# Sums gathered by adding transfers, scans and final part in one block: a graph network on one Trainium2 core

## Chip, core and metric

The kernel runs on one core of a Trainium2 chip. The metric is the device time of one execution in microseconds; the changed kernel is compared with the one before by the median of its runs.

## What is computed

Two graph layers on N = 12500 nodes with 64 features and E = 200000 edges, sorted by target (`dst`). The first is an attention layer, the second a message-passing layer with two small networks and batch norms. The part that matters here is the second:

```python
h = relu(layernorm(x))
out = concat([h[src], edge_attr], axis=1)            # 200000 x 128
out = relu(bn(out @ W1a + b1a, g1a, be1a)) @ W2a + b2a
out = segment_sum(out, dst, num_segments=12500)
out = concat([h, out], axis=1)
return x + relu(bn(out @ W1b + b1b, g1b, be1b)) @ W2b + b2b
```

`bn` takes mean and variance over all edges (first) or all nodes (second), so each product is finished before what follows it can be scaled.

## The kernel before

Edges are cut into C = 98 chunks of 2048 (CE). Nodes are padded to NP = 12544 and cut into NG = 14 groups of GP = 896 (G = 7 columns of 128). The kernel is a row of blocks; at the end of each block all engines meet. Each engine's instructions are written out by hand in its own order, and semaphores order them against each other.

*Attention stage* (to about 2187 us): not touched.

*Edge stage* (2187 to about 4180 us, lines 1002 to 1295). For each chunk GpSimd gathers 16 times 128 rows of `h1_table` (L278, through `gather`), TensorE transposes (L1113), multiplies by `w1a` (L1122, L1125, and L1135 for the even rows), ACT copies out of PSUM (L1205, L1210), VectorE takes statistics (L1279) and copies even rows (L1272), SP stores z and even rows to DRAM. GpSimd may overwrite a gathered chunk once its transposes are done (`s_t`). Beside it, the node side of the last network, z1 = W1b_top^T h, is made for the 14 groups in `h_part`: SP loads a group (L1040), TensorE transposes (L1097) and multiplies (L1103), ACT copies to one of two buffers `z1_part` (L1190), SP stores it to `z1_store` in DRAM (L1046). Four groups (AHEAD) are made ahead of chunk 0, the others one in each turn. VectorE begins the stage by adding b2b to all of `x_sb` (L1237), SP stores that to `x1_nodes` (L1057) behind the four `h_part`s.

*Scan stage* (lines 1361 to 1527). A chunk's z is loaded (L975), rectified by ACT (L1415), added in pairs (L1480) and scanned along the edges by VectorE (L1487; a mask row broadcast by TensorE, L1445, restarts it at each node), transposed by TensorE (L1457), copied by ACT (L1422) and stored (L1373) into the first halves of z's rows. GpSimd first gathers the rows of the even table for all 98 columns (L1402) into `even_rows_n`; in the turns 10 to 23 VectorE scales, shifts and selects them, a group a turn (L1501 to L1505), and signals `s_evens`. As soon as enough chunks are copied (`need_i`, against `s_uc`), GpSimd gathers the running sums of a node group (L1357, `sum_gathers`) into `got_sums`, which lies over `x_sb` and `h_sb`. Group 13 needs the last chunk and is gathered in the next block.

*Final part* (lines 1555 to 1677). VectorE adds `even_rows_n` and `got_sums` for a group (L1617), TensorE transposes (L1566), ACT copies (L1597), TensorE multiplies by `w_sum` (L1574), VectorE adds z1 (L1624), which SP has loaded into `big` in four pieces (L1659), and takes statistics (L1627). `norm_of` makes scale and shift (L985 to L998, L1601), ACT rectifies a group (L1607), TensorE multiplies by `w2b` (L1585), VectorE adds the residual rows (L1651), which SP has loaded back from `x1_nodes` (L1661), and SP stores the result (L1669).

Of the kernel before, what the change touches and what calls it, by code (L numbers as in the profile page):

```python
# [61 lines left out]
def build(  # L62
# [66 lines left out]
    with ctx:  # L129
# [18 lines left out]
        z1_store = dram("z1_store", [P, NP])  # L148
# [70 lines left out]
        got_sums = nodes[:, 0:NP].rearrange("p (i d) -> p i d", d=HID)  # L219
# [721 lines left out]
        s_xb = sem("s_xb")  # L941
# [3 lines left out]
        s_hzs = sems("s_hzs")  # L945
# [8 lines left out]
        z1_part = [late[:, STAGING + (1 + b) * GP:STAGING + (2 + b) * GP] for b in range(2)]  # L954
        assert STAGING + 3 * GP <= NP and NG - AHEAD < C // 2
# [46 lines left out]
        with nc.Block() as blk:  # L1002
# [14 lines left out]
            def _(sp):  # L1017
# [25 lines left out]
                def store_h(g):  # L1043
                    b, n = h_buffer(g)
                    sp.wait_ge(s_hzc, g + 1)
                    sp.dma_start(z1_store.rearrange("f (g n) -> g f n", n=GP)[g], z1_part[b]).then_inc(s_hzs[b], 16)  # L1046
# [5 lines left out]
                for g in range(AHEAD):  # L1052
                    if g + 2 <= AHEAD:
                        load_h(g + 2)
                    store_h(g)
                sp.wait_ge(s_xb, 1)
                sp.dma_start(x1_nodes.rearrange("(p i) d -> p i d", i=NC), x_sb).then_inc(s_byp, 16)  # L1057
                def turn(t, left=0):
                    load(t * 2 + 1, 1, t * Q)
                    if left:  # L1060
                        store_h(t + (AHEAD - 1))
                        if left > 1:
                            load_h(t + AHEAD)
# [3 lines left out]
                turn(0)  # L1067
                with sp.Fori(1, NG - AHEAD) as t:
                    turn(t, left=2)
                turn(NG - AHEAD, left=1)  # L1070
                with sp.Fori(NG - AHEAD + 1, C // 2 - 1) as t:
                    turn(t)
# [14 lines left out]
                sp.wait_ge(s_byp, 48)  # L1087
                sp.wait_ge(s_hzs[0], 16 * (NG - 2))
                sp.wait_ge(s_hzs[1], 32)
# [82 lines left out]
            def _(act):  # L1172
# [9 lines left out]
                def h_part(g, following):  # L1182
                    b, n = h_buffer(g)
# [5 lines left out]
                    freed(act, s_hzs[b], n * 16)  # L1189
                    nc.scalar.copy(z1_part[b].rearrange("f (k n) -> f k n", k=2),  # L1190
# [5 lines left out]
                for g in range(AHEAD):  # L1196
                    h_part(g, g + 2 if g + 2 <= AHEAD else None)

                def turn(t, left=0):
                    if left:  # L1200
                        h_part(t + (AHEAD - 1), t + AHEAD if left > 1 else None)
# [24 lines left out]
                with act.Fori(1, NG - AHEAD) as t:  # L1226
# [8 lines left out]
            def _(dve):  # L1235

                nc.vector.tensor_tensor(x_sb[:, :, :], x_sb[:, :, :],  # L1237
# [464 lines left out]
```

## Time and profile before

| | us |
|---|---|
| median of 3 runs (lowest, highest) | 4785.51 (4783.43, 4793.38) |
| the profiled execution | 4781.14 |
| its span | 4779.4 |
| TensorE, VectorE, ACT, GpSimd busy | 2696.3, 2268.7, 1618.1, 3282.9 |
| mean granted TensorE clock | 0.715 of full speed |

The granted clock has two levels: 1.00 is 2.4 GHz and 0.50 is 1.2 GHz. Busy shares are averages over stages with different limits, so they don't say what a change in one stage is worth. POOL is GpSimd, DVE is VectorE, PE and PEld are TensorE's products and weight loads, SPq is SP's queue. A released wait stands behind a row as [idle us <- what released it].

### The profile page before, as it was taken

To read this page: it belongs to the slowest core of one execution; us is meant where nothing else is said; L and a number is where in the kernel's file an instruction comes from. 1 tells how busy PE (TensorE), PEld (TensorE's weight loads), DVE (VectorE), ACT (ScalarE), POOL (GpSimd) and SP (SyncE) were. 2 spreads that over 40 slices of the span, in tenths; PEclk is the share of its full clock that TensorE was granted. 3 is DMA by queue.
4 is the path that set the end of the run, shared out by engine and by line. 5 is a ranking of instruction groups with operands and counts; after the bars stand their busy time and mean duration, and the time that the engine had idled before them with its cause. 6 is when DMAs were issued, how large, how long until landed. Compare 5 with 4: busy or idle time off the path is not lost. (4 is left out here: it accounts for less than half of the span.)

```text
span 4779.4 us, 51273 instructions
## 1 busy us (share of the span) xinstructions
PE 2696.3 (56%) x13018; PEld 1767.6 (37%) x13018; DVE 2268.7 (47%) x6967; ACT 1618.1 (34%) x3259; POOL 3282.9 (69%) x3445
## 2 busy tenths in 40 slices
PE   4444444444444444305778777777777777756666
PEld 3334434333443343302333333333333333333335
DVE  6666666666666666653222222222222222377884
ACT  4333222222222222322333333333333333366662
POOL 3777777777777777766777777777777777572240
PEclk7666666666666666656888888888888888855556
DMA  3222222222222222234555444444444444499983
GB/s 82 62 54 54 54 54 54 54 54 54 54 54 54 54 54 54 53 51 135 149 149 147 132 132 132 132 132 132 132 132 132 132 132 132 142 354 348 341 320 119
DMA packets 435139, 571.92 MB, mean 120 GB/s; under 512 B 309037, under 2 KB 313448, under 8 KB 409389
## 3 DMA queue, kind: packets, MB, share of 16 engines
q1 hardware_dynamic: 324988, 451.63, 29.3%
q0 software_dynamic: 109824, 120.01, 12.0%
q14 instruction: 16, 0.13, 0.0%
q8 instruction: 7, 0.11, 0.0%
q10 hardware_dynamic: 304, 0.03, 0.0%
HBM read 293.06 MB, written 278.35 MB: 120 GB/s over the span
## 5 line engine op out<-in xcount | busy, mean ns | idle before, releaser
L278 POOL DMA_INDIRECT work<-node_table,idx x1568 | 1485.2, 947 | 539.7 <-issue 465.6
L278 POOL DMA_INDIRECT big<-h_table,idx x1568 | 1483.1, 946 | 494.7 <-issue 472.3
L711 PE MATMUL banks<-tgt_n,big 128*128 128x98 f32 x3136 | 618.8, 389 | 901.5 <-ACT big L576 901.5
L1279 DVE BATCH_NORM_STATS2 work<-banks 128x512 f32 (+1 forms) x392 | 273.9, 699 | 1440.5 <-PE banks L1122 1440.5
L711 PEld LDWEIGHTS banks<-tgt_n,big 128*128 128x128 f32 x3136 | 602.5, 300 | 918.4 <-ACT big L576 918.4
L1210 ACT COPY big<-banks 128x512 f32<-128x512 f32 x392 | 405.0, 1033 | 794.3 <-PE banks L1126 792.4
L1113 PE MATMUL banks<-ident,big 128*128 128x128 f32 x1568 | 275.6, 318 | 455.5 <-DMA big<-h_table,idx 454.9
L660 DVE SCALAR_TENSOR_TENSOR work<-work,expo 128x65 f32<-128x65 f32 x1568 | 453.6, 289 | 74.9 <-ACT work L587 1.7
L582 ACT ACTIVATE expo<-expd 128x32 f32<-128x32 f32 x98 | 22.5, 229 | 1365.5 <-DVE expd L648 1365.5
L1122 PE MATMUL banks<-big,w1a 128*128 128x512 f32 x784 | 453.8, 663 | 18.1 <-ACT big L1205 18.1
L631 DVE CUSTOM_DVE_ANT_0 big<-banks,big 128x98 f32<-128x98 f32 x1568 | 289.0, 255 | 299.3 <-PE banks L711 299.2
L1125 PE MATMUL banks<-big,w1a 128*128 128x512 f32 x784 | 423.2, 623 | 0.0
L1113 PEld LDWEIGHTS banks<-ident,big 128*128 128x128 f32 x1568 | 206.2, 161 | 558.0 <-issue 532.5
L1205 ACT COPY big<-banks 128x512 f32<-128x512 f32 x392 | 237.9, 607 | 501.0 <-PE banks L1113 498.7
L599 DVE TENSOR_TENSOR big<-banks,late 128x2048 bf16<-128x2048 f32 x196 | 389.9, 2029 | 0.1
L587 ACT ACTIVATE work<-work,expo 128x64 f32<-128x64 f32 x1568 | 384.6, 334 | 0.0
L1357 POOL DMA_INDIRECT nodes<-z_rows_d,sum_i x98 | 111.0, 1133 | 252.5 <-ACT work L1422 217.6
L1135 PE MATMUL banks<-w1a,big 128*128 128x128 f32 x1568 | 259.3, 288 | 0.0
L1125 PEld LDWEIGHTS banks<-big,w1a 128*128 128x128 f32 x784 | 161.2, 206 | 211.8 <-issue 188.4
L1135 PEld LDWEIGHTS banks<-w1a,big 128*128 128x128 f32 x1568 | 205.2, 191 | 87.4 <-issue 87.4
L705 PE MATMUL banks<-big 128*128 128x98 bf16 x1568 | 106.2, 231 | 232.6 <-DVE counts L635 232.6
L1126 PE MATMUL banks<-late,ones_row 1*128 1x256 bf16 x392 | 237.2, 605 | 0.0
(237 smaller groups left out, 3118.0 us busy)
## 6 DMA issues: line engine op xcount, KB each, us to landing
z_rows_d<-big SPq DMA_DIRECT2D x98, 1024.0 KB, 4.1
big<-z_rows_d SPq DMA_DIRECT2D x98, 1024.0 KB
att_sums<-work SPq DMA_DIRECT2D x98, 528.0 KB
even_table<-work SPq DMA_DIRECT2D x98, 512.0 KB, 5.8
z_rows_d<-work SPq DMA_DIRECT2D x98, 512.0 KB, 5.5
big<-in_edge_attr_dram SPq DMA_DIRECT2D x97, 512.0 KB
work<-node_table,idx POOLq DMA_INDIRECT x1568
big<-h_table,idx POOLq DMA_INDIRECT x1568
```

The costliest lines, as they stand in the source:

```text
L278: nc.gpsimd.indirect_dma_start(tile, None, table_, bass.IndirectOffsetOnAxis(ap=idx[b][:, i:i + 1], axis=0)).then_inc(signal, 16)
L587: last = nc.scalar.activation(rows[b][:, j, 0:D], rows[b][:, j, 0:D], ACT.Copy, scale=expo[b][:, 1, j:j + 1])
L599: last = nc.vector.tensor_tensor(tile, count_ps[:, 0:width].unsqueeze(1).broadcast_to([P, J, width]), wide(number[:, columns], J, width), ...
L631: last = nc.vector.tensor_tensor_reduce(picked[:, j, :], scores_of(j), hot_lo[b][:, j, :], 1.0, 0.0, ALU.mult, ALU.add, accum_out=tgt_e[b] ...
L660: ins = nc.vector.scalar_tensor_tensor(sums[b][:, j, 0:WR], last, expo[b][:, 0, j:j + 1], rows[b][:, j, :], ALU.mult, ALU.add)
L711: last = nc.tensor.matmul(scores_of(j), hot_t[:, j * P:(j + 1) * P], tgt_n[:, :], start=True, stop=True)
L1113: last = nc.tensor.transpose(bank[q % 2][:, k * P:(k + 1) * P], edge_in[b][:, 4 * q + k, :], ident[:, :])
L1122: nc.tensor.matmul(bank[2 + q % 2][:, :], w1a[:, :], edges, start=True, stop=True).then_inc(s_z[b], 1)
L1125: nc.tensor.matmul(bank[4 + q % 2][:, :], w1a[:, :], edges, start=True, stop=False)
L1135: last = nc.tensor.matmul(bank[6 + q // 2][:, k * P:(k + 1) * P], edge_t[b][:, j * P:(j + 1) * P], w1a[:, :], start=True, stop=True)
L1210: nc.scalar.copy(z_sb[b].rearrange("f (p j) -> f j p", j=J)[:, 4 * q:4 * q + 4, :], bank[4 + q % 2][:, :].rearrange("f (j p) -> f j p", p= ...
L1279: nc.vector.bn_stats(bn[:, n(q)], bank[2 + q % 2][:, :]).then_inc(s_zb[b], 1)
```

## The change

1. The sum gathers add to `even_rows_n` in the transfer (`compute_op=ALU.add`); `got_sums` and L1617 go. Each group's gathers also wait for its even rows (`s_evens`).
2. The final part joins the block of the scans on all engines, and its loops are unrolled. TensorE's first node group waits for the gathers of groups 0 to 11 (`s_nrow[0]`), the last two for theirs. Gathers of group 13 are issued in the same loop as the others.
3. z1 of groups 0 to 6 (KEPT) is copied to `z1_kept`, over `h_sb`, and stays; groups 7 to 13 are stored in DRAM through one buffer, and loaded in one transfer behind the last store of the scans.
4. `x_sb` is stored to `x1_nodes` at the start of the edge stage, ahead of `load_h(2)` to `load_h(4)`, and loaded back in the node order as soon as it has landed; it stays on chip. b2b is added in the final part, a group at a time.

```diff
-        got_sums = nodes[:, 0:NP].rearrange("p (i d) -> p i d", d=HID)
...
-        z1_part = [late[:, STAGING + (1 + b) * GP:STAGING + (2 + b) * GP] for b in range(2)]
+        z1_part = late[:, STAGING + GP:STAGING + 2 * GP]
+        KEPT = NG // 2
+        z1_kept = nodes[:, NC * D:NC * D + KEPT * GP]
...
                 load_h(0)
                 load_h(1)
                 load(0, 0, 0)
-                for g in range(AHEAD):
-                    if g + 2 <= AHEAD:
-                        load_h(g + 2)
-                    store_h(g)
-                sp.wait_ge(s_xb, 1)
                 sp.dma_start(x1_nodes.rearrange("(p i) d -> p i d", i=NC), x_sb).then_inc(s_byp, 16)
-                def turn(t, left=0):
+                for g in range(2, AHEAD + 1):
+                    load_h(g)
+                sp.wait_ge(s_byp, 48)
+                sp.dma_start(x_sb.rearrange("p (g r) d -> p g r d", r=G),
+                             x1_nodes.rearrange("(g p r) d -> p g r d", p=P, r=G)).then_inc(s_xr, 16)
+                def turn(t, left=0, stored=True):
...
                     act.wait_ge(s_hz, g + 1)
-                    freed(act, s_hzs[b], n * 16)
-                    nc.scalar.copy(z1_part[b].rearrange("f (k n) -> f k n", k=2),
+                    if kept:
+                        z1 = z1_kept[:, bass.ds(g * GP, GP)]
+                    else:
+                        z1 = z1_part
+                        freed(act, s_hzs, (g - KEPT) * 16)
+                    nc.scalar.copy(z1.rearrange("f (k n) -> f k n", k=2),
...
-                nc.vector.tensor_tensor(x_sb[:, :, :], x_sb[:, :, :],
-                                        b2b_rows[:, :].unsqueeze(1).broadcast_to([P, NC, D]), ALU.add).then_inc(s_xb, 1)
...
-                nc.gpsimd.indirect_dma_start(got_sums[:, i, :], None, z_rows_d,
-                                             bass.IndirectOffsetOnAxis(ap=sum_i[:, i:i + 1], axis=0)
-                                             ).then_inc(s_nrow[max(0, g - (NG - 3))], 16)
+                nc.gpsimd.indirect_dma_start(even_rows_n[:, i, :], None, z_rows_d,
+                                             bass.IndirectOffsetOnAxis(ap=sum_i[:, i:i + 1], axis=0),
+                                             compute_op=ALU.add).then_inc(s_nrow[max(0, g - (NG - 3))], 16)
...
+                sp.wait_ge(s_add, C)
+                sp.dma_start(big[:, 0:(NG - KEPT) * GP], z1_store).then_inc(s_xr, 16)
                 for b in range(2):
                     sp.wait_ge(s_us[b], 16 * (C // 2))
                 sp.sem_inc(s_uc, 2)
...
-                for g in range(NG - 1):
+                for g in range(NG):
                     stored = nc.gpsimd.value_load(need_i[:, g:g + 1], min_val=3, max_val=C + 2)
-                    pool.wait_ge(s_zrs[1], 16 * (C // 2))
+                    pool.wait_ge(s_evens, g + 1)
                     pool.wait_ge(s_uc, stored)
                     sum_gathers(g)
...
+                def transposed(g):
+                    b = g % 2
+                    if g == 0:
+                        pe.wait_ge(s_nrow[0], 16 * G * (NG - 2))
+                    elif g >= NG - 2:
+                        pe.wait_ge(s_nrow[g - (NG - 3)], 16 * G)
+                    freed(pe, s_ntd, max(0, g - 1))
+                    for i in range(G):
+                        last = nc.tensor.transpose(banks[:, 2 * b * B + i * P:2 * b * B + (i + 1) * P],
+                                                   even_rows_n[:, g * G + i, :], ident[:, :])
+                    last.then_inc(s_nt, 1)
...
+                transposed(0)
+                for g in range(NG):
+                    if g + 1 < NG:
+                        transposed(g + 1)
+                    multiplied(g)
...
+                for g in range(NG):
+                    if g == KEPT:
+                        dve.wait_ge(s_xr, 32)
+                    dve.wait_ge(s_nz, g + 1)
+                    z1_halves = z1_of(g).rearrange("f (k n) -> f k n", k=2)
+                    nc.vector.tensor_tensor(z1_halves, product_banks(g % 2), z1_halves, ALU.add).then_inc(s_nzc, 1)
...
+                for g in range(NG):
+                    here = x_sb[:, g * G:(g + 1) * G, :]
+                    V(nc.vector.tensor_tensor(here, here, b2b_rows[:, :].unsqueeze(1).broadcast_to([P, G, D]), ALU.add))
+                    dve.wait_ge(s_no, g + 1)
+                    nc.vector.tensor_tensor(here, bank[6 + g % 2][:, 0:G * D].rearrange("p (i d) -> p i d", d=D),
+                                            here, ALU.add).then_inc(s_noc, 1)
```

## Rows read from the trace of the kernel before

**Rows 1.** Busy us by stage (x instructions): PE, PEld, DVE, ACT, POOL, then clock, DMA, GB/s

```profile
2190.00:4151.00 1961.00, 1469.67 (x5194) 724.60 (x5194) 406.04 (x608) 627.91 (x912) 1482.73 (x1568) 0.85 0.50 136
...
4688.00:4727.00 39.00, 30.73 (x133) 16.92 (x131) 38.16 (x50) 10.86 (x12) 0.00 (x0) 1.00 0.34 126
4734.00:4776.00 42.00, 41.98 (x196) 41.79 (x196) 8.12 (x13) 14.42 (x13) 0.00 (x0) 0.50 0.19 71
```

**Rows 2.** The same view of L1487 alone: DVE busy, clock, DMA share, GB/s

```profile
4190.00:4320.00 130.00, 64.25 (x28) 0.50 0.99 367
4390.00:4650.00 260.00, 126.59 (x54) 0.50 0.94 339
```

**Rows 3.** Timeline (start, us, instruction) around the end of the scans

```profile
4639.35 0.94 POOL L1357 DMA_INDIRECT nodes<-z_rows_d,sum_i  x1 [9.71 <-ACT work L1422]
...
4656.24 1.97 PE L1457 MATMUL banks<-ident,big 128*128 128x128 f32 x8 [0.51 <-DVE big L1487]
4657.62 0.94 POOL L1357 DMA_INDIRECT nodes<-z_rows_d,sum_i  x1 [8.74 <-ACT work L1422]
...
4673.90 1.09 DVE L1617 TENSOR_TENSOR work<-late,nodes 128x896 f32<-128x896 f32 x1 [17.72 <-PEq L1361]
...
4682.36 1.07 POOL L1357 DMA_INDIRECT nodes<-z_rows_d,sum_i  x1 [0.30 <-issue]
```

**Rows 4.** The chain that ended last: start, us, what

```profile
4673.80 7.70 DMA big<-z_store
...
4693.90 1.01 DVE big L1624
...
4728.41 1.16 DVE work L1627 x2
...
4733.94 42.06 PE banks L1585 x196
```

**Rows 5.** Gathers of L1357, ns and landing; below, queue 0 from 4180 to 4660 us

```profile
L1357 POOL DMA_INDIRECT nodes<-z_rows_d,sum_i x98: 938/945/1869, 4331.8 to 4682.4; - x98
...
DMA to landing us min/median/max: 2.4/5.8/7.9
...
q0 software_dynamic: 5852, 12.00, 8.5%
```

**Rows 6.** Timeline of PE: one node group at 0.50, one at 1.00

```profile
4682.67 1.76 PE L1566 MATMUL banks<-ident,work 128*128 128x128 f32 x7 [5.86 <-DVE work L1617]
4684.22 3.19 PE L1574 MATMUL banks<-work,w_sum 128*128 128x448 f32 x4
...
4722.58 0.98 PE L1566 MATMUL banks<-ident,work 128*128 128x128 f32 x7 [0.61 <-DVE work L1617]
4723.40 3.17 PE L1574 MATMUL banks<-work,w_sum 128*128 128x448 f32 x8
```

**Rows 7.** As rows 1, shorter stretches, for the clock

```profile
4686.00:4688.00 2.00, 2.00 (x8) 1.07 (x8) 0.55 (x1) 0.00 (x0) 0.00 (x0) 0.59 1.02 408
...
4729.00:4731.00 2.00, 0.00 (x0) 0.00 (x0) 1.86 (x6) 0.00 (x0) 0.00 (x0) 0.50 0.00 0
2194.00:2217.00 23.00, 19.04 (x45) 10.48 (x44) 6.29 (x27) 6.63 (x10) 17.52 (x18) 0.50 0.51 139
```

**Rows 8.** Timeline at the start of the edge stage, DVE and POOL

```profile
2187.93 6.69 DVE L1237 TENSOR_TENSOR nodes<-nodes,b2b_rows 128x6272 f32<-128x6272 f32 x1 [1.26 <-PEq L764]
...
2190.76 4.67 POOL L278 DMA_INDIRECT big<-h_table,idx  x1 [17.19 <-DMA h_table<-nodes]
```

**Rows 9.** Timeline of SP, PE and POOL in the first turn of the edge stage

```profile
2195.37 0.55 SPq L1040 DMA_DIRECT2D work<-h_table  x1
...
2219.76 10.91 SPq L1022 DMA_DIRECT2D late<-pen_rows  x1
...
2225.03 0.66 PE L1113 MATMUL banks<-ident,big 128*128 128x128 f32 x4
...
2234.47 0.94 POOL L278 DMA_INDIRECT big<-h_table,idx  x1 [0.30 <-issue]
```

More of the change, by code:

```diff
@@ L1066, in turn @@
                     store(t * 2 + 1, 1, t)
[L1067 to L1068 removed]
+                turn(0, stored=False)
+                with sp.Fori(1, KEPT - AHEAD + 1) as t:
+                    turn(t, left=2, stored=False)
+                with sp.Fori(KEPT - AHEAD + 1, NG - AHEAD) as t:
                     turn(t, left=2)
@@ L1225, in _ @@
                 turn(0)
-                with act.Fori(1, NG - AHEAD) as t:
+                with act.Fori(1, KEPT - AHEAD + 1) as t:
+                    turn(t, left=2, kept=True)
+                turn(KEPT - AHEAD + 1, left=2)
+                with act.Fori(KEPT - AHEAD + 2, NG - AHEAD) as t:
                     turn(t, left=2)
@@ L1395, in _, with rows_of @@
                 sp.sem_inc(s_uc, 2)
+                def rows_of(g):
+                    return out[g * P * G:(g + 1) * P * G, :].rearrange("(p r) d -> p r d", r=G)
+                for g in range(NG - 1):
+                    sp.wait_ge(s_noc, g + 1)
+                    sp.dma_start(rows_of(g), x_sb[:, g * G:(g + 1) * G, :]).then_inc(s_out, 16)
+                sp.wait_ge(s_noc, NG)
+                first, whole = (NG - 1) * P * G, (N - (NG - 1) * P * G) // G
+                for lo, hi in ((0, whole // 16 * 16), (whole // 16 * 16, whole)):
+                    sp.dma_start(out[first + lo * G:first + hi * G, :].rearrange("(p r) d -> p r d", r=G),
+                                 x_sb[lo:hi, NC - G:NC, :]).then_inc(s_out, 16)
+                sp.dma_start(out[first + whole * G:N, :].rearrange("(o r) d -> o r d", o=1),
+                             x_sb[whole:whole + 1, NC - G:NC - G + (N - first) % G, :]).then_inc(s_out, 16)
+                sp.wait_ge(s_out, 16 * (NG + 2))
             @blk.gpsimd
@@ L1644, in _ @@
                 dve.wait_ge(s_nzb, NG)
                 norm_of(dve, s_sd2, bn2, N, NP, vecs[:, 4:5], vecs[:, 5:6], s_bn2, False)
-                dve.wait_ge(s_byg, 64)
-                def turn(t):
-                    for b in range(2):
-                        here = cols(t, b, G)
-                        dve.wait_ge(s_no, group(t, b))
-                        nc.vector.tensor_tensor(x_sb[:, here, :], bank[6 + b][:, 0:G * D].rearrange("p (i d) -> p i d", d=D),
-                                                x_sb[:, here, :], ALU.add).then_inc(s_noc, 1)
```

190 lines of the change are left out of this document (59 added, 131 removed).

## The prediction

> **What bounds the kernel now.** I read the table by stage first, then the chain of waits, then the timeline around its links. The table [rows 1] says what the granted TensorE clock and GpSimd do in each stage. In the edge stage GpSimd is busy 1482.7 us of 1961 with 1568 gathers, and the rest is a gap of 0.30 us after each (0.95 + 0.30 = 1.25 us a gather): GpSimd's issuing is the stage. In the node part TensorE is at 2.4 GHz (1.00), in the last part at 1.2 GHz (0.50) and without a pause.
>
> The scan stage advances one chunk per 4.8 us, whatever the DMA engines do: the scan's busy time, 64.25 us at 2.34 us a scan, makes 27 scans in 130 us, a share of 0.99 of the DMA engines beside it; later it is 54 scans in 260 us at 0.94 [rows 2]. GpSimd was gathering at full rate in the first of these and in bursts in the second, so the loop over ACT, VectorE and TensorE sets the pace.
>
> Then comes the part that this change is about. TensorE's last transposes of the scans end at 4658.2; VectorE's next instruction starts at 4673.9, after 17.7 us idle, released at the block's end; GpSimd's gathers of group 12 begin at 4657.6 and the one of group 13, the last, at 4682.4, because those seven stand in the next block [rows 3]. The chain [rows 4] shows what follows: 7.7 us for the first piece of z1, then one node group after another on VectorE, 1.09 for L1617 [rows 3], 1.01 for L1624 and 1.16 for L1627, 3.2 us with what overlaps and the gaps, ending at 4729.6; then the normalization, and 42.1 us of products by w2b from 4733.9.
>
> **The change, part by part.** All sums are made against the profiled execution: 4781.1 us, span 4779.4, so 1.7 us lie outside the span. The median of the three runs is 4785.5; I add the difference to it.
>
> *One block, no L1617, z1 at hand.* The adding gathers leave the sum in even_rows_n, and TensorE may start the node groups at 4658.2: it asks for groups 0 to 11 only, whose last seven gathers begin at 4639.4 [rows 3] and land at most 7.9 us after their issue [rows 5]: 4639.4 + 7 x 1.25 + 7.9 = 4656.1. z1 of groups 0 to 6 is on chip. That of groups 7 to 13 is loaded behind the last store, at about 4660; 1.8 MB of it took 7.7 us before [rows 4], so 3.2 MB take 14 at most and are there by 4674, and group 7 needs it near 4680. VectorE's group is now 1.01 + 1.16 = 2.2 us, so TensorE becomes the bound. Its group, from the timeline [rows 6]: at 1.2 GHz the seven transposes 1.55 us (start to start) and the two products 3.19, together 4.74; at 2.4 GHz 0.82 and 3.17 / 2 = 1.59, together 2.41.
>
> So the clock is the term to settle. The scan stage runs at 0.50. Before, after a wait, TensorE worked without a gap from 4682.67 at 0.50 and the clock rose between 4686 and 4688, some 5 us later; it had fallen again by 4729, 2 us after the last product, in the pause of the normalization [rows 1, 6, 7]. In the changed kernel nothing makes TensorE wait from 4656.2 on, as each copy out of PSUM hides behind the product of the group before. I take 5 us at 1.2 GHz, with bounds 0 and 10: 5 / 4.74 = 1.05 groups, then 12.95 x 2.41 = 31.2, the last product ending at 4658.2 + 36.2 = 4694.4. VectorE needs 1.01 + 1.16 + 0.1 more, then as before 4733.94 - 4729.57 = 4.4 us of normalization and first rectifying [rows 4]: the w2b products start at 4701.1 where they started at 4733.9. **Gain 32.8.** The pause of TensorE is 6.7 us (7.4 before), so the clock falls again and the last part keeps its 42.1 us. Each us more or less at the low clock is worth 0.5 us: 30.4 to 35.3.
>
> *Group 13's supply.* The gathers of group 12 keep GpSimd until 4657.6 + 7 x 1.25 = 4666.4, group 13's, no longer held by the block's end, follow until 4675.2 and land by 4683. TensorE asks for them at 4694.4 - 2 x 1.59 - 0.82 = 4690.4: 7 us to spare. What the trace does not show is an adding gather. Plain gathers of 64 KB are 0.94 to 1.87 us on GpSimd and land in 2.4 to 7.9 us [rows 5]. I take the plain price for both. Cost 0 up to 1.7 us a gather.
>
> *Adding transfers beside the scans.* Queue 0 kept 16 engines busy for 8.5% of 480 us = 41 us in 184 gathers, 0.222 us each [rows 5]. If adding doubles that, a group of seven asks 7 x 0.444 = 3.1 us in 19 us, 16% of the engines; the gathers of even rows asked 0.222 / 1.25 = 18% for 130 us and did not slow the scans [rows 2]. Cost 0; bound if nothing hid it 84 x 0.222 = 18.6. Below nothing it cannot go, since no transfer is left out here. The new wait on s_evens only delays groups 0 to 2; nobody waits for them until 4658.
>
> *b2b moved.* L1237 goes from the start of the edge stage. It is VectorE's, where nothing waits for it but SP's x1 store; yet the first gather beside it took 4.67 us instead of 0.94 and ended at 2195.4, just after L1237, 2187.9 to 2194.6 [rows 8]. GpSimd never waits for data in the rest of the stage, so 3.7 us come off everything behind. **Gain 3.7**, bounds 0 and 3.7. The Trainium skill, "SBUF — State Buffer", Who interferes with whom, says that a VectorE instruction with two SBUF inputs contends with a GpSimd instruction that reads SBUF; L1237 has two, though one is a broadcast row. The row above is in keeping with it. At the end, fourteen additions of 448 elements, half of what L1617 had, return on VectorE, beside 42.1 / 14 = 3.0 us of TensorE a group: nothing.
>
> *Order on SP in the edge stage.* The x1 store now goes ahead of load_h(2) to load_h(4). In the trace the issue behind that store was held 10.9 us [rows 9]. It takes the place of the issue at 2195.4, so load_h(2) waits until about 2207 and, on landing, its transposes start some 3 us later than so far. The rest of TensorE's first work follows it, chunk 0's last transposes at 2228 to 2229 instead of 2225.0 to 2225.7; GpSimd asks for them at 2234.5 - 3.7 = 2230.8. Hidden, with 2 to 3 us to spare; without that cover up to 3 us of the 3.7 go. Reloading x_sb (3.2 MB, from about 2212) competes only with loads wanted after that. The seven z1 stores left out and the copies straight into z1_kept are beside GpSimd's stream: nothing. Unrolled code in place of loops: nothing.
>
> Sum: -32.8 - 3.7 = -36.5 us, so 4744.6 against 4781.1, and **4749 us** against the median.
>
> **The rivals.**
> 1. *The clock never rises* in the joined part. For it: in 23 us of node products at the start of the edge stage TensorE was busy 19.0 us, at 0.50 throughout [rows 7], and the w2b products are gapless and stay at 0.50 [rows 1]. Against: those use 65 of 128 rows or 64 output columns, and the very same transposes and products rose before. Then 14 x 4.74 = 66.4, end at 4724.6, products from 4731.3: gain 2.6 + 3.7, 4779 us. The Trainium skill, "TensorE: Matmul & The Clock Gate", Part 4, says that transposes don't count as busy for the clock in the way products do; by it this rival grows, as 1.55 of 4.74 us are transposes.
> 2. *Supply sets the end*: an adding gather costs GpSimd 2.5 us instead of 1.25. From 1.7 us on it decides: 4657.6 + 14 x 2.5 + 7.9 = 4700.5 for group 13, 10.8 late: 4760.
> 3. *Extra DMA traffic is paid in the scans*: the 18.6 us above, 4768. The Trainium skill, "DMA: Bandwidth & Descriptors", Rules for kernel authors, says that an accumulating transfer reads its destination and writes it later, which speaks for such extra traffic. For it in the trace: a share of 0.94 already; against: rows 2.
> 4. *Slower than before*: adding works row by row and holds the engines so long that the scans wait for their loads. It gives back the gain at 36.5 / 84 = 0.43 us more per gather (three times 0.222) and more; at six times, 84 x 5 x 0.222 = 93 us, 4842.
> 5. *The clock stays up* into the w2b products, halving them: 4728. Against: the pause is as long as the one in which it fell.
> That the change does nothing is excluded, as the end of the block at 4673.9 is gone in any case.
>
> **How the numbers follow.** Forecast 0.64; rival 1 0.08; rival 2 0.09; rival 3 0.09; rival 4 0.07; rival 5 0.03. The likeliest case has 4746 to 4754 by its own bounds (clock 2.4 either way, 3.7 of the first gather not got). The range 4742 to 4772 takes in rivals 2 and 3 and leaves 0.18 out. A measurement tells 0.2%, 9.6 us: faster is below 4776, the forecast, rivals 2, 3 and 5, 0.85; within 0.2% rival 1, 0.08; slower rival 4, 0.07.
>
> **What would show it.** Right: L1357's median near 0.95 us and group 13 landed before TensorE's last transposes; scans still 4.8 us a chunk after the first adding gather; the first gather of the edge stage near 1 us and all later starts 3.7 us earlier; TensorE without a wait between scans and node groups; the clock up within 10 us of their start; VectorE idle before L1624. Wrong: a scan period over 4.8 us in bursts, a pause of TensorE before groups 0, 12 or 13, a clock of 0.50 to 4725, GpSimd waiting at chunk 2.

## The result, and the profile after

The changed kernel takes 4746.1 us (median of 4 runs, 4744.6 to 4747.1) where the kernel before takes 4785.0 (4 runs, 4783.4 to 4793.4): a ratio of 0.9918, with a 95% interval of 0.9906 to 0.9930. It is faster by 38.9 us on the medians; the prediction had 4749 and the range 4742 to 4772. The two profiled executions are 4781.1 and 4744.6 us, with spans of 4779.4 and 4742.8: 36.6 us less inside the span. Two slow executions, 8681.5 us of the kernel with VectorE's addition and 11178.6 us of the kernel before, are left out of the medians below. All lines below are those of the changed kernel: L277 is the edge gather, L1361 the adding gather, L1574 the scan, L1506 the scans' last transposes, L1521 and L1533 the node transposes and their products, L1621 and L1624 VectorE's node addition and its statistics, L1547 the w2b products.

**Where the 36.6 us came from.** The timelines of PE, POOL and the chain, at three points of the kernel, answer to [rows 3, 4, 8]. First the start of the edge stage and its last gather (start, us, instruction):

```profile
2192.82 0.94 POOL L277 DMA_INDIRECT big<-h_table,idx  x1 [17.30 <-DMA h_table<-nodes]
...
4148.72 0.94 POOL L277 DMA_INDIRECT big<-h_table,idx  x1 [0.30 <-issue]
```

Then the last scan transposes, GpSimd's gathers of groups 12 and 13 (fourteen rows, the first and the last shown), the last node groups of TensorE, and the chain's link to w2b:

```profile
4655.28 1.97 PE L1506 MATMUL banks<-ident,big 128*128 128x128 f32 x8 [0.51 <-DVE big L1574]
...
4656.63 1.54 POOL L1361 DMA_INDIRECT late<-z_rows_d,sum_i  x1 [4.73 <-ACT work L1459]
...
4680.68 1.54 POOL L1361 DMA_INDIRECT late<-z_rows_d,sum_i  x1 [0.30 <-issue]
...
4683.81 0.93 PE L1521 MATMUL banks<-ident,late 128*128 128x128 f32 x7
4684.58 1.67 PE L1533 MATMUL banks<-work,w_sum 128*128 128x448 f32 x4
4686.08 0.93 PE L1521 MATMUL banks<-ident,late 128*128 128x128 f32 x7
4686.85 3.17 PE L1533 MATMUL banks<-work,w_sum 128*128 128x448 f32 x8
...
4697.39 42.06 PE banks L1547 x196
```

The first gather of the edge stage starts 2.1 us later than in the profile before (2192.82 against 2190.76). That is the attention stage, which the change leaves alone: over all kernels of this study the first gather began between 2190.3 and 2194.8. From first to last gather it is 1955.9 us, 1959.7 before: 3.8 less. From there to the scans' last transposes it is 506.6 us, 505.8 before: 0.8 more, as this stretch varies (506.1 to 507.6 in the kernels below that leave the scans as they are). So the scans' last transposes start at 4655.28 against 4656.24, 3.8 - 2.1 - 0.8 = 1.0 earlier but for rounding. From their end to the start of the w2b products it is 4697.39 - 4657.25 = 40.1 us, where it was 4733.94 - 4658.21 = 75.7: **35.6 us less**, and 1.0 + 35.6 is the 36.6 of the span. Behind that point nothing changed: 42.06 us of w2b products in both.

The table by stretch shows why the node part is short (columns as in [rows 1]):

```profile
4656.00:4658.00 2.00, 2.00 (x11) 2.00 (x10) 0.00 (x0) 0.66 (x1) 1.37 (x1) 0.50 0.65 262
4658.00:4660.00 2.00, 1.77 (x13) 1.35 (x12) 0.00 (x0) 1.80 (x3) 1.70 (x2) 0.97 0.60 158
4668.00:4690.00 22.00, 22.00 (x104) 13.85 (x102) 21.60 (x30) 8.15 (x9) 12.09 (x8) 1.00 0.42 80
4692.00:4694.00 2.00, 0.00 (x0) 0.00 (x0) 1.93 (x4) 0.00 (x0) 0.00 (x0) 0.57 0.00 0
4697.00:4740.00 43.00, 42.05 (x196) 41.89 (x196) 15.50 (x27) 14.86 (x14) 0.00 (x0) 0.50 0.19 70
```

TensorE does not wait between the scans and the node groups. The clock stands at 0.50 to 4658 and at 0.97 in the two microseconds after; from 4668 to 4690 TensorE is busy in every microsecond at 1.00. It falls at about 4692, in the pause of the normalization (4690.0 to 4697.4), and the last part runs at 0.50 as before.

**The adding gathers.** The answer on L1361 over its 98 gathers, and the page's row of queue 0:

```profile
L1361 POOL DMA_INDIRECT late<-z_rows_d,sum_i x98: 1536/1545/2388, 4394.3 to 4680.7; - x98
...
DMA to landing us min/median/max: 3.2/7.7/12.8
...
q0 software_dynamic: 120800, 120.01, 15.2%
```

They cost GpSimd 1.54 us each where plain ones cost 0.94 [rows 5], land in 7.7 us at the median where it was 5.8, and queue 0 holds 15.2% of the engines over the span where the page before has 12.0%: 0.152 x 4742.8 - 0.120 x 4779.4 = 147 us of 16 engines more, 1.5 us a gather. None of it reached the scans. From the last edge gather to their last transposes it is 506.6 us, and 507.4 in the same kernel with plain gathers, below. Their busy time is as before [rows 2], 28 scans (the 28th cut by the window's edge) in 130 us and 54 in 260 (the view of L1574 alone: DVE busy, clock, DMA share, GB/s):

```profile
4190.00:4320.00 130.00, 64.42 (x28) 0.50 0.98 366
4390.00:4650.00 260.00, 126.57 (x54) 0.50 1.02 340
```

**The start of the edge stage.** SP's timeline, which answers to [rows 9], and chunk 0's last transposes:

```profile
2196.72 0.37 SPq L1052 DMA_DIRECT2D x_nodes<-nodes  x1
2198.02 14.50 SPq L1041 DMA_DIRECT2D work<-h_table  x3
2212.56 0.65 SPq L1056 DMA_DIRECT2D nodes<-x_nodes  x1
...
2229.80 0.66 PE L1114 MATMUL banks<-ident,big 128*128 128x128 f32 x4
```

The issues behind the x1 store were held, 14.5 us for three, and chunk 0's transposes ended at 2230.5, 4.8 us later than before; 2.1 of the 4.8 are the later start of the stage. GpSimd asks for them at about 2232.8. It never waited: all of its idle time over the stage is the gap between issues, beside the wait before its first gather and nine gaps of 0.3 us that are put down to TensorE (the waits of POOL):

```profile
POOL big L277 <- issue: 474.8, 1558, 0.3
POOL big L277 <- DMA h_table<-nodes: 17.3, 1, 17.3
POOL big L277 <- PE banks L1114: 2.7, 9, 0.3
```

### The profile page after: what moved, and what is told of

The parts are those of the page before. It is cut to its first block and busy times, and to the rows that moved or that the text cites. A ratio compares the mean times of both kernels' runs of the same rounds, so it can differ in the third digit from the quotient of the medians.

```text
span 4742.8 us, 51087 instructions
## 1 busy us (share of the span) xinstructions
PE 2692.1 (57%) x13018; PEld 1764.9 (37%) x13018; DVE 2257.0 (48%) x6966; ACT 1618.5 (34%) x3259; POOL 3333.9 (70%) x3445
## 3 DMA queue, kind: packets, MB, share of 16 engines
q0 software_dynamic: 120800, 120.01, 15.2%
## 5 line engine op out<-in xcount | busy, mean ns | idle before, releaser
L277 POOL DMA_INDIRECT work<-node_table,idx x1568 | 1485.3, 947 | 540.2 <-issue 473.3
L277 POOL DMA_INDIRECT big<-h_table,idx x1568 | 1479.3, 943 | 494.8 <-issue 474.8
L1361 POOL DMA_INDIRECT late<-z_rows_d,sum_i x98 | 163.5, 1668 | 199.1 <-DVE late L1592 86.9
```

What stands on the lines that cost most here:

```text
L277: nc.gpsimd.indirect_dma_start(tile, None, table_, bass.IndirectOffsetOnAxis(ap=idx[b][:, i:i + 1], axis=0)).then_inc(signal, 16)
```

## The experiments

Ten kernels ran, in three sets on different chips. Ratios are to the kernel before as it was timed in the same set: a median of 4787.4 us for the first set (the kernel without L1237, plain gathers, two blocks, VectorE's addition), 4782.4 for the second (five kept groups, the two with nine products in the pause, 32 gathers more) and 4790.5 for the third (one operand, four products), where it had been 4785.0 beside the changed kernel. So a difference between medians of two sets holds some microseconds that are not the edit's. A kernel that was executed once has one time. Since the start of the edge stage and the length of the two long stages vary by a few microseconds between executions, the main measure of each is a stretch inside one trace: from the end of the scans' last transposes to the w2b products (75.7 us before, 40.1 after), or the first gather.

### L1237 away from the first gather

The kernel before, without the addition of b2:

```diff
-                sp.wait_ge(s_xb, 1)
                 sp.dma_start(x1_nodes.rearrange("(p i) d -> p i d", i=NC), x_sb).then_inc(s_byp, 16)
...
-                nc.vector.tensor_tensor(x_sb[:, :, :], x_sb[:, :, :],
-                                        b2b_rows[:, :].unsqueeze(1).broadcast_to([P, NC, D]), ALU.add).then_inc(s_xb, 1)
```

> The kernel before without L1237, the addition of b2b, and without SP's wait for it; b2b is left out of the result. Theory (the long VectorE addition holds up GpSimd's first gather of the edge stage): that gather falls from 4.67 us to about 0.94, and the stretch from its start to the start of the last gather of the stage from 1959.7 us to 1956.0; the time falls by 3.7 us, less than one look can tell. Rival (the gather is slow because it is the first of the block or because its table has just landed): 4.67 us and 1959.7 us stay.

```profile
2194.79 0.95 POOL L278 DMA_INDIRECT big<-h_table,idx  x1 [17.19 <-DMA h_table<-nodes]
```

The first gather takes 0.95 us in place of 4.67. The stretch from it to the last gather is 1957.9 us: 1.8 less than before, not 3.7. That stretch is not constant: over the executions in which the first gather is short it is 1955.9 to 1956.3 us in seven and 1957.9 to 1959.5 in four. The sums over all 1568 gathers tell the two things apart, as the idle time is the same 494.7 us (the groups of POOL in the stage, of the kernel before and of this one):

```profile
L278 POOL DMA_INDIRECT big<-h_table,idx x1568 | 1483.1, 946 | 494.7 <-issue 472.3 <-DMA h_table<-nodes 17.2 <-PE banks L1113 5.2
L278 POOL DMA_INDIRECT big<-h_table,idx x1568 | 1481.3, 945 | 494.7 <-issue 472.6 <-DMA h_table<-nodes 17.2 <-PE banks L1112 4.9
```

Without the first gather that is 1478.4 us before and 1480.4 here: the other gathers took 2.0 us more in this execution, and that covers the missing 1.9. In the changed kernel they sum to 1478.4 again. So the stalled gather and its 3.7 us in this stage are shown; that the whole of it comes off the end is not. The one execution took 4784.8 us, which can't show 3.7 us.

### Which kind of VectorE instruction blocks the gather

L1237 replaced by an instruction of the same length with one operand in SBUF:

```diff
-                nc.vector.tensor_tensor(x_sb[:, :, :], x_sb[:, :, :],
-                                        b2b_rows[:, :].unsqueeze(1).broadcast_to([P, NC, D]), ALU.add).then_inc(s_xb, 1)
+                nc.vector.tensor_reduce(stat[:, 3, :], x_sb[:, :, :], AX.X, ALU.add).then_inc(s_xb, 1)
```

> The kernel before with L1237 (VectorE addition of b2 over 128x3584 with two operands in SBUF, 6.69 us) replaced by one reduction over the same 3584 columns with a single operand in SBUF, about as long, its result unread; b2 is left out of the residual, so the values differ. It asks what made the first gather (4.67 us beside L1237, 0.95 without it) slow. Theory: the second SBUF operand of VectorE's instruction; then the first gather takes about 0.95 us although VectorE is as busy. Rival: any long VectorE instruction; then it takes about 4.7 us again. The stretch from first to last gather should be some 3.7 us shorter in the first case, as without L1237.

```profile
2187.48 6.69 DVE L1237 TENSOR_REDUCE stat<-nodes 128x98 f32<-128x6272 f32 x1 [1.25 <-PEq L764]
...
2190.32 0.94 POOL L278 DMA_INDIRECT big<-h_table,idx  x1 [17.19 <-DMA h_table<-nodes]
```

(The row counts 6272 elements; the expectation's 3584 was wrong.) VectorE is busy for the same 6.69 us across the first gather, and the gather takes 0.94 us. From first to last gather it is 1956.3 us; the one execution took 4778.8 us. So VectorE's work as such does not hold the gather. This agrees with the rule in the Trainium skill, "SBUF — State Buffer", Who interferes with whom, for two SBUF inputs. The same section also reports a probe in which `tensor_tensor` did not stall a DMA; here an indirect gather was held beside one, 4.67 us against 0.94, and it ended 0.8 us after the addition [rows 8].

The reduction differs from L1237 in two things, the second operand and the output of 98 elements instead of 6272. The scan stage parts the two. The pair addition (L1480 before, L1567 in the changed kernel) has two inputs in SBUF, the scan has one and its mask in PSUM, and both write 128x1024 elements to SBUF. In the profile before, from 4190 to 4320 us, 25 gathers of even rows took more than 0.95 us, up to 1.86; all 25 began during a pair addition and ended 0.8 us after it. The 27 that ran beside a scan alone took 0.94 to 0.95. So it is the second operand from SBUF and not the size of the output. One such gather of the changed kernel:

```profile
4306.76 1.23 DVE L1567 TENSOR_TENSOR work<-big 128x1024 f32<-128x1024 f32 x1
4307.00 1.80 POOL L1439 DMA_INDIRECT late<-even_table,ends_i  x1 [0.30 <-issue]
```

### The adding gathers against plain ones

The changed kernel without `compute_op`; the sums then lack the even rows' own part:

```diff
-                                             bass.IndirectOffsetOnAxis(ap=sum_i[:, i:i + 1], axis=0),
-                                             compute_op=ALU.add).then_inc(s_nrow[max(0, g - (NG - 3))], 16)
+                                             bass.IndirectOffsetOnAxis(ap=sum_i[:, i:i + 1], axis=0)
+                                             ).then_inc(s_nrow[max(0, g - (NG - 3))], 16)
```

> The changed kernel with plain gathers in place of adding ones, so the addition to the even rows is left out. Theory (adding costs GpSimd 1.54 instead of 0.94 us a gather and the DMA engines more time, and all of it is hidden): gathers back at 0.94 us, queue 0's share of the span from 15.2% to about 12%, and the same time, 4744 to 4748 us. Rival (the extra traffic is paid in the scans): a shorter scan stage and up to 18 us less, 4728 us.

```profile
L1361 POOL DMA_INDIRECT late<-z_rows_d,sum_i x98: 938/944/1942, 4393.5 to 4671.9; - x98
```

4746.5 us (4743.0 to 4747.5), 0.9917 of before with an interval of 0.9900 to 0.9933: the changed kernel's own time. 0.6 us of GpSimd and 1.5 us of queue 0 for each of 98 gathers cost nothing at the end. The last gather starts 8.8 us earlier (4671.9 against 4680.7), and it is waited for in neither. From the scans' end to the w2b products it is 39.8 us against 40.1.

### The joined block

The changed kernel with the block's end put back: the node part stands in a second block, and group 13's gathers with it. The diff below shows GpSimd's part; the node part of each other engine moves in the same way.

```diff
-                for g in range(NG):
+                for g in range(NG - 1):
                     stored = nc.gpsimd.value_load(need_i[:, g:g + 1], min_val=3, max_val=C + 2)
```

> The changed kernel with the end of the block put back between the scans and the final part; gathers of group 13 are issued in the second block. Adding transfers, kept z1 and kept residual rows stay. Theory (the join is the larger part of the gain): GpSimd ends group 12 at 4669.6, the last gather lands up to 8 us later, so TensorE starts its node groups near 4678 instead of 4657, at 1.2 GHz again, which costs 2 us more; 20 + 2 = 22 us more, 4768 us. Rival (the join only moves a wait that the loads of z1 or the gathers would make anyway): under 5 us more, at most 4751 us.

```profile
4660.18 1.97 PE L1480 MATMUL banks<-ident,big 128*128 128x128 f32 x8 [0.51 <-DVE big L1510]
...
4683.84 3.22 PE L1598 MATMUL banks<-ident,late 128*128 128x128 f32 x14 [21.70 <-PEq L1381]
4684.45 1.54 POOL L1361 DMA_INDIRECT late<-z_rows_d,sum_i  x1 [10.28 <-POOLq L1381]
...
4725.11 3.22 PE L1624 MATMUL banks<-w2b,work 128*128 128x64 f32 x14 [7.36 <-ACT work L1586]
```

```profile
4684.00:4686.00 2.00, 2.00 (x10) 2.00 (x10) 0.00 (x0) 0.40 (x1) 1.54 (x1) 0.50 0.00 0
4686.00:4690.00 4.00, 4.00 (x18) 2.79 (x18) 0.95 (x1) 1.61 (x3) 3.09 (x2) 0.77 0.29 37
```

4771.6 us (4769.7 to 4772.3), 0.9966 of before (0.9954 to 0.9979). On the medians that is 25.5 us more than the changed kernel, of which about 2.4 is the difference between the sets. TensorE stands still for 21.7 us and starts at 4683.8, where the expectation had 4678. From the scans' last transposes to the w2b products it is 4725.11 - 4662.15 = 63.0 us, 22.8 more than joined; the node part itself, from its own start to w2b, takes 41.3 us against 4697.39 - 4657.05 = 40.3. That 1 us is mostly the clock: after the long wait it rises later, a mean of 0.77 over 4686 to 4690 being 0.50 until about 4687.8, 4.0 us after the start at 4683.84. So the join is worth 22.8 of the 35.6 us, about two thirds, and group 13's gathers, which before began behind the block's end, come with it. This is the join's worth beside adding gathers: group 12's seven take until 4674.2 here, 12.6 us from their start, where plain ones took 8.4 before, and they are the last instructions ahead of the block's end. With plain gathers the second block would start some 4 us sooner, which is an estimate from these two numbers.

### The addition on VectorE

Plain gathers, and an addition of 128 x 896 on VectorE ahead of each group's transposes, as L1617 was, but in the joined block (it adds the gathered rows to themselves, so only its time is that of the sum):

```diff
+                def part_sums(g):
...
+                    rows = even_rows_n[:, g * G:(g + 1) * G, :]
+                    nc.vector.tensor_tensor(node_sums[g % 2].rearrange("p (i d) -> p i d", d=HID), rows, rows,
+                                            ALU.add).then_inc(s_nsum, 1)
```

> The changed kernel with plain gathers and with VectorE's addition of 896 elements a group back in front of the transposes, in the joined block (it adds the gathered rows to themselves, so the even rows are left out of the sum). Theory (without that addition TensorE bounds the node groups at 2.27 us, with it VectorE at 1.08 + 1.08 + 1.15 = 3.2 us as in the kernel before): 14 x 0.93 = 13 us more, 4759 us. Rival (the addition hides beside TensorE's work): within 3 us of 4746.

```profile
4673.07 1.08 DVE L1623 TENSOR_TENSOR work<-late 128x896 f32<-128x896 f32 x1
4674.06 1.08 DVE L1635 TENSOR_TENSOR nodes<-banks,nodes 128x896 f32<-128x896 f32 x1
4675.18 1.15 DVE L1638 BATCH_NORM_STATS2 work<-nodes 128x6 f32<-128x448 f32 x2
4676.25 1.07 DVE L1623 TENSOR_TENSOR work<-late 128x896 f32<-128x896 f32 x1
```

4758.2 us (median of three, fastest 4756.9), 0.9939 of before (0.9919 to 0.9959). From the scans' end to the w2b products it is 4710.98 - 4660.22 = 50.8 us, 10.6 more than in the changed kernel; the medians differ by 12.1, with 2.4 between the sets. A group takes 4676.25 - 4673.07 = 3.18 us against 2.27, and VectorE has next to no gap; 13 x (3.18 - 2.27) = 11.8 is the estimate from it. So the adding transfers are worth some 11 us.

The four kernels form a square, in the stretch from the scans' end to w2b (kept z1 goes along in the first step of either way):

| | VectorE adds | the gathers add |
|---|---|---|
| two blocks | 75.7 (before) | 63.0 |
| one block | 50.8 | 40.1 (changed) |

So the adding gathers don't need the join to bring a gain: in two blocks they and the kept z1 bring 12.7 us, and in one block, where both kernels keep z1, they bring 10.6.

### How much z1 must stay on chip

`KEPT = 5` in place of 7: nine groups of z1 come back from HBM.

> The changed kernel with z1 of five groups kept on chip instead of seven, nine loaded behind the scans. Theory (keeping them is worth nothing by itself as long as the load is hidden): 4.1 MB from 4659 land near 4671 and group 5 wants them near 4672.7, so VectorE waits less than 2 us and the time stays within 2 us of 4746. Rival (the kept products are a part of the gain): VectorE waits several us at group 5 and all that follows is later by as much.

```profile
4673.31 1.09 DVE L1621 TENSOR_TENSOR big<-banks,big 128x896 f32<-128x896 f32 x1 [1.89 <-DMA big<-z_store]
```

4744.6 us in one execution. The w2b products start at 4697.39, to the hundredth as in the changed kernel, but that is chance: the scans end at 4655.77, 1.5 us earlier than there, and from their end to w2b it is 41.6 us against 40.1. VectorE waited 1.9 us for the load, and from then on it ran without a gap to its last statistics, at 2.18 us a group against TensorE's 2.27. Nine groups win back at most 9 x 0.09 = 0.8 us of the 1.9, so some 1.1 us of the wait is left, and TensorE's pause ahead of w2b is 8.03 us instead of 7.37. So keeping seven groups rather than five is worth about 1 us. With seven there is no wait: the load, issued at 4658.8, has landed 14.2 us later, and VectorE takes up group 7 at 4677.3.

### Filling the pause of the normalization

The pause costs the last part its clock. Nine products whose result nobody reads keep TensorE busy through it:

```diff
+                for _ in range(9):
+                    nc.tensor.matmul(bank[0][:, 0:H], w_sum[:, :], late[:, 0:H], start=True, stop=True)
                 pe.wait_ge(s_nzc, NG)
```

> The changed kernel with nine products of 448 columns, whose results nobody reads, on TensorE in the 7.4 us pause of the normalization (9 x 0.75 = 6.75 us at 2.4 GHz). Theory (the pause lets the clock fall, and the w2b products can't raise it again but would keep it): the clock stays at 1.00 over the pause, the 42.1 us of w2b products become 21 to 28 us, and the time falls by 14 to 21 us to 4725 to 4732. Rival (the w2b products, 64 columns for each 128-column weight load, can't even hold the clock): it falls within a few us of their start and the time falls by 1 to 4 us.

```profile
4689.53 6.93 PE L1543 MATMUL banks<-late,w_sum 128*128 128x448 f32 x18
4697.06 22.07 PE L1549 MATMUL banks<-w2b,work 128*128 128x64 f32 x196 [0.60 <-ACT work L1481]
```

```profile
4705.00:4718.00 13.00, 13.00 (x119) 13.00 (x118) 9.58 (x17) 9.08 (x8) 0.00 (x0) 1.00 0.42 154
```

**4723.8 us** (4723.2 to 4725.9), 0.9876 of before (0.9860 to 0.9893). The medians differ by 22.3 us from the changed kernel's, of which 2.6 is between the sets; from the scans' end to the end of the span it is 4722.5 - 4656.7 = 65.8 us against 85.6, **19.7 less**. The w2b products take 22.1 us at 1.00 in place of 42.1 at 0.50, with 0.60 us of waiting ahead of them.

### Does the last part need help to keep its clock?

The same, and one unread product of 448 columns behind each of the 14 groups of w2b products:

```diff
                     last.then_inc(s_no, 1)
+                    nc.tensor.matmul(bank[1][:, 0:H], w_sum[:, :], late[:, 0:H], start=True, stop=True)
```

> As the kernel with nine products in the pause, and one product of 448 columns more behind each of the 14 groups of w2b products. If the w2b products hold the clock themselves: 14 x 0.75 = 10.5 us slower than that kernel. If they don't: the extra products may hold it, a group then takes 1.5 + 0.75 = 2.25 us instead of 3.0, and the time is 10 us below the changed kernel, 4736 us; if not even these hold it, a group takes 3.0 + 1.5 us and the time is 21 us above, 4767.

4733.5 us (4733.2 to 4733.9), 0.9896 (0.9879 to 0.9912), 9.7 more than with the nine alone; 14 x 0.75 = 10.5 is what the products cost by themselves. The last part holds 2.4 GHz without them. The w2b products by themselves did not bring the clock up in 42 us once it had fallen [rows 1].

### Half a filling

Four products in place of nine:

> The changed kernel with 4 unread products of 448 columns in the pause of the normalization in place of nine; nothing is left out. Four fill about 3 us of the 7.4 us pause, at its start, and leave some 4 us idle. Theory: the granted clock falls with any such pause, so the 196 w2b products take 42 us and the median is that of the changed kernel, about 4746. Rival: the clock rides over a pause of 4 us; then they take 22 us and the median is about 4724, as with nine. A clock that falls but later would show w2b in between.

```profile
4702.41 42.05 PE L1549 MATMUL banks<-w2b,work 128*128 128x64 f32 x196 [4.36 <-ACT work L1481]
```

```profile
4699.00:4700.00 1.00, 0.00 (x0) 0.00 (x0) 0.78 (x5) 0.03 (x1) 0.00 (x0) 1.00 0.00 0
4700.00:4701.00 1.00, 0.00 (x0) 0.00 (x0) 0.60 (x4) 0.26 (x1) 0.00 (x0) 0.90 0.00 0
4701.00:4702.00 1.00, 0.00 (x0) 0.00 (x0) 0.63 (x2) 0.87 (x1) 0.00 (x0) 0.50 0.00 0
```

4751.4 us (4749.6 to 4754.4), 0.9921 (0.9903 to 0.9938). TensorE ends its four at 4698.05 and is idle for 4.36 us; the clock is at 1.00 for two of them, at 0.50 from 4701, and w2b takes 42.05 us. Half a filling buys nothing. The median is 5 us above the changed kernel's, as the kernel before was slower in this set too, and the same 5 us stand at the end of the scans, ahead of the edit: their last transposes start at 4660.22 instead of 4655.28, and from their end to w2b it is 40.2 us against 40.1.

### More adding gathers beside the scans

To see what the bound on the traffic was worth, 32 adding gathers more, behind the 98 of the even rows:

```diff
+                pool.wait_ge(s_even, 16 * NC)
+                for i in range(32):
+                    nc.gpsimd.indirect_dma_start(even_rows_n[:, i, :], None, even_table,
+                                                 bass.IndirectOffsetOnAxis(ap=ends_i[:, i:i + 1], axis=0),
+                                                 compute_op=ALU.add).then_inc(s_even, 16)
```

> The changed kernel with 32 more adding gathers of 64 KB, back to back right behind the 98 gathers of the even rows (they add those rows again, so the result differs). They run from about 4316 to 4375 us beside scans that are else undisturbed. Theory (adding makes the transfers long but takes little from the loads of the scans, and the loop over ACT, VectorE and TensorE has the slack): a chunk still takes 4.8 us in that stretch, and the time stays within 3 us of 4746. Rival (queue 0's share went up by 147 us of 16 engines for 98 adding gathers, 1.5 us each, and this is capacity taken from the loads): at one gather in 1.85 us the engines are asked for more than they have, a chunk takes 6 us or more in that stretch, and the time rises by 15 to 50 us.

```profile
4378.02 1.55 POOL L1444 DMA_INDIRECT late<-even_table,ends_i  x1 [0.30 <-issue]
4394.27 1.54 POOL L1444 DMA_INDIRECT late<-even_table,ends_i  x1 [14.71 <-issue]
```

```profile
4399.51 1.09 DVE L1593 TENSOR_TENSOR late<-late,scale_row 128x896 f32 x1 [17.31 <-DMA late<-even_table,ends_i]
```

4760.8 us in one execution, 14.7 more than the changed kernel, where the theory had up to 3 and the rival 15 to 50. In the trace the stretch from the last edge gather to the scans' last transposes is 18.2 us longer (524.7 against 506.6). The rival's cause did not come: the scans did not slow while the gathers ran: a scan of the same buffer started every 9.6 us (4331.85, 4341.48, 4351.03, 4360.66, 4370.21, 4379.85), 4.8 a chunk. What failed was the gathers' own rate: GpSimd issued 30 at 1.85 us, stopped for 14.7 us, and the 32 that began at 4323.0 had landed by 4399.5, 76.5 / 32 = 2.4 us each. VectorE waited 17.3 us for them, and that is most of the 18.2. Since the expectation counted them at their issuing rate, it missed the wait. So the result doesn't show adding transfers to be free; it shows that they pay in their own landing and not in the scans' loads.

## Why the prediction held, and where its sizes were off

**The total was closer than its parts.** Inside the span 36.5 us were forecast and 36.6 came off. The joined part gave 2.8 us more than forecast, and 2.1 us of a later start and 0.8 us of a longer scan stage, which are no effects that the prediction had, took them away again. That these cancel is luck.

**The joined part: right in its mechanism, 32.8 forecast, 35.6 measured.** TensorE became the bound, from a start without a wait, in the order told. Three sizes were off. The clock rose about 1 us after the node transposes began (4657.05; 0.97 from 4658 on) and not 5: 4 us at half price, 2.0 us. A group at 2.4 GHz is 2.27 us (4686.08 - 4683.81), not 2.41: 13 x 0.14 = 1.8 us. The prediction took half of a row of eight products, 3.17 / 2 = 1.59, where from one group's first product to the next transposes it is 1.50 (4684.58 to 4686.08), since the row's length holds the end of its last product as well; and 0.82 for the transposes, from a TensorE that was held up between groups [rows 6], where it is 0.77. The pause behind the last product was 7.4 us, not 6.7. Together 2.0 + 1.8 - 0.7 = 3.1, against the 2.8 that the forecast was short. The runs split the gain in that stretch: undoing the join costs 22.8 us, undoing the addition in the transfers 10.6. The first sets where the node part starts and the second its pace. Together they are 33.4 of the 35.6; the other 2.2 are the kept z1 and what the steps have in common, which no run parts.

**The low clock beside a rising one.** The term "I take 5 us, with bounds 0 and 10" went by the profile before, where TensorE came out of a wait of many microseconds. In the changed kernel the clock was up 1.0 us after the node transposes began. That is one draw. In the eight kernels of one block the rise came between 0.4 us ahead of that start and 2.5 us behind it, at about 4655.5 where the start is 4655.81 (plain gathers) and at 4658.0 where it is 4655.56 (five kept groups). After a wait it came later: 4.0 us behind the start with two blocks, 4.8 to 5.2 in the kernel before and the two made from it. In part this is so because TensorE is at work already when the node part begins. Counted from the start of the scans' last transposes, behind which it has gaps of 0.4 us at most, the rise came after 1.1 to 4.3 us, which meets the 4.0 to 5.2 of a start from a wait. So the forecast's 5 us was too long for a start without a wait; what decides within the spread is open.

**Rival 1, the clock that never rises**, fell: 1.00 over the node part. The consequence that the prediction drew from the Trainium skill, "TensorE: Matmul & The Clock Gate", Part 4, did not come: a stream in which the transposes take 0.77 of each 2.27 us was granted 2.4 GHz and kept it. The same part of the Trainium skill says that the high clock doesn't engage for transposes, and here the measurement is otherwise. The seven transposes take half as long at 1.00 as at 0.50 (0.93 us against the 1.76 of [rows 6], both with overlap), so they have the faster clock too. With plain gathers the rise came during the scans' last eight transposes, when TensorE had run nothing but transposes since 4648.4:

```profile
4654.37 1.60 PE L1506 MATMUL banks<-ident,big 128*128 128x128 f32 x8 [0.51 <-DVE big L1574]
```

They take 1.60 us where eight take 1.97 at 0.50, and the clock is at 1.00 from 4655.5. So transposes did not keep the clock down here.

**Group 13's supply: hidden, but by less than told.** "I take the plain price for both" was the step that missed. An adding gather is 1.54 + 0.30 = 1.85 us of GpSimd, so the fourteen from 4656.63 end their issuing at 4682.2. The answer on the last seven has a landing of 3.2 to 4.9 us from the issue:

```profile
L1361 POOL DMA_INDIRECT late<-z_rows_d,sum_i x7: 1545/1545/1547, 4669.6 to 4680.7; - x7
...
DMA to landing us min/median/max: 3.2/3.3/4.9
```

So the last landed between 4683.9 and 4685.6, and TensorE took it up at 4686.08: 0.5 to 2.2 us to spare where 7 were forecast. Rival 2's point of 1.7 us a gather was passed, and it still did not decide, as the landing of these last gathers is 3.3 us and not the 7.9 put into it. (The rival's own sum has a slip: 4700.5 is 10.1 us behind 4690.4, not 10.8.)

**Rival 3 and rival 4, adding traffic paid in the scans**: neither came. Plain and adding gathers give the same time. The size was badly off, though: the prediction doubled 0.222 us, and 1.5 us a gather were added, more than the sixfold of rival 4. That the scans didn't slow at it (1.02 of the DMA engines, as the view counts them) means that in this stage the share is not a price in others' time. The rival's rule, so much share in, so much delay out, did not hold here. The Trainium skill, "DMA: Bandwidth & Descriptors", Rules for kernel authors, says that an accumulating transfer reads its destination and writes it later. The queue's busy share is in keeping with it, 15.2% against 12.0 at the same 120.01 MB counted; no delay of anyone else followed here.

**b2b moved: 3.7 forecast, 3.8 found between the two profiles, 3.7 shown at the gather.** The one-operand run and the gathers beside the pair additions tie it to the second SBUF operand, and the sum of the other gathers is the same in both profiles. That all of it reaches the end is likely and not shown, as the stretch varies by up to 3.6 us between executions.

**SP's order: right.** Hidden with 2.3 us to spare (2230.5 against about 2232.8), where 2 to 3 were told. Counted from the first gather, chunk 0's transposes came 2.7 us later, where some 3 were told.

**The last part: right.** The clock fell in the pause, and the 42.06 us stayed. Rival 5 did not come by itself; the filling shows what it was worth, 19.7 us in the trace, where 21 were forecast (4749 - 4728).

## What to carry to other kernels

When a part is made shorter, ask what the engine that bounds it next has just been doing: coming from the scans' transposes without a wait, TensorE had its fast clock some microseconds sooner than from a wait, and a clock that never rose would have cost 30 by the prediction's sum. Look at the last pause ahead of a long gapless stretch on TensorE: here 7 us of unread products bought 20 us of a stretch that held the high clock but did not reach it by itself, and 3 us of them bought nothing. And move an addition into a gather only where the gather's own issue and landing have room; here the cost was on GpSimd's queue and in the landing, not in the neighbours' loads.

## What the runs showed of the hardware that was not expected

- An adding gather of 64 KB costs GpSimd 1.54 us to a plain one's 0.94, and 1.5 us more of 16 engines' time as the page counts it, while loads beside it keep their pace. A long row of them drains at 2.4 us each beside the scans' traffic, under the rate of issue, and GpSimd stood still for 14.7 us after 30.
- The clock rose between 0.4 us ahead of the node part's start and 2.5 us behind it when TensorE came from the scans (eight traces), and 4 to 5 us behind it when it came from a wait (four traces: 4.0 with two blocks, 5.0 before). In two of the eight it rose while TensorE was doing nothing but transposes.
- Products with 128 x 128 weights and 64 columns hold 1.00 for 22 us once there, and run 42 us at 0.50 without a rise if they start there. In the half-filled pause the clock was still at 1.00 two microseconds after the last product and at 0.50 three microseconds after it.
- A gather of 64 KB that began 0.2 us or more into a VectorE addition with two inputs in SBUF ended 0.8 us or more after it, whether the addition took 1.23 us or 6.69; beside a scan with one input in SBUF and as large an output, 27 of 27 took 0.94 to 0.95 us.
- A DMA issue behind the 3.2 MB store was held for most of 14.5 us on SP's queue, in the same place as the 10.9 us before [rows 9].
